# The second half of an expert layer and of a position MLP moved into the first attention steps

## The edit

The coefficients, down projections and additions of experts' tokens 512 to 1023 leave the prologue and are placed in step 0; the first scores wait for four tiles. The second stage of the position MLP is placed in steps 0 to 2, with its normalisation on GpSimd. SiLU is computed as (tanh(z/2) + 1) * z, with the half folded into the weights: tanh on ScalarE, one more operation on VectorE. Null-value products of layers 2 and 3 go to steps 3 and 4, and their null-key products to the end of the same steps. The first tile's `queries_ones` move from GpSimd to VectorE, and several orders ahead of step 0 are changed. The moved matmuls use bank 5, which the attention lends between its groups.

```diff
         m_h = scratch[:, 2560:3584].rearrange("p (s c) -> p s c", s=STEPS)
...
-        hidden = [a[:].rearrange("p r c -> p (r c)")[:, STEPS * P * i:STEPS * P * (i + 1)]
-                  for a, i in ((probs, 0), (probs, 1), (probs_t, 0), (probs_t, 1), (probs_t, 2))]
+        m_h2 = q_n[:].rearrange("p (s i) d -> p s (i d)", s=STEPS)
+        m_stage = ((m_h, m_act), (m_h2, m_h2))
+
+        def hidden(c, half):
+
+            ring, slot = (probs, 2 * c) if c < 2 else (probs_t, 2 * c - 4)
+            return ring[:, slot:slot + 2, 256 * half:256 * (half + 1)]
...
-            sp.wait_ge(m_out_sb, 2)
...
+            def normalize_positions():
+                pool.wait_ge(m_rstd_ready, 2)
+                for i in range(STEPS):
+                    pool.tensor_scalar(m_h2[:, i, :], m_h2[:, i, :], m_mv[:, i, 0:1], m_rstd[:, i:i + 1],
+                                       ALU.subtract, ALU.mult).then_inc(m_norm_ready, 1)
...
@@ -473,6 +487,7 @@
                     pool.wait_ge(attn_in, ATTN_LOADS)
                 else:
                     pool.wait_ge(late_in, LATE_LOADS)
+                    pool.wait_ge(m_out_sb, 2)
                     pool.wait_ge(tables_made, l)
                 pool.tensor_tensor(q_n[:], w_q[:, l, :].rearrange("p (h d) -> p h d", h=HEADS),
                                    null_kl[:, l:l + 1, :].to_broadcast([P, HEADS, DH]), ALU.mult
...
+                if layer == 0 and s == 0:
+                    normalize_positions()
+                if layer == 0 and s % 2 == 1 and s // 2 + 1 < ROWS:
+                    causal(s // 2 + 1)
                 if s >= 1:
                     output_rstd(Step(layer, s - 1))
                 if after.exists():
                     input_rstd(after)
-                if layer == 0 and s % 2 == 1 and s // 2 + 1 < ROWS:
-                    causal(s // 2 + 1)
                 spread_reciprocals(Step(layer, s), 0)
                 if m.exists():
                     for g in range(GROUPS):
                         queries_ones(m, g)
                 if layer == 0 and s == 0:
                     null_lengths()
-                if layer == 0 and s < LAYERS - 1:
-                    null_products(s + 1)
+                if layer == 0 and 3 <= s < LAYERS + 2:
+                    null_products(s - 2)
 
             masked = pool.to_reg(-BIG)
...
-            for g in range(GROUPS):
-                queries_ones(Step(None, 0), g)
...
-            def normalize_positions(stage):
-                act.wait_ge(m_shift_ready, stage + 1)
-                for i in range(STEPS):
+            def normalize_positions(l):
+                act.wait_ge(m_shift_ready, 1)
+                for i in range(ROWS * l, ROWS * (l + 1)):
                     act.activation(m_h[:, i, :], m_h[:, i, :], ACT.Identity, bias=m_shift[:, i:i + 1],
                                    scale=m_rstd[:, i:i + 1]).then_inc(m_norm_ready, 1)
 
-            def position_silu(stage, l):
+            def position_tanh(stage, l):
 
                 act.wait_ge(m_t_ps, 2 * stage + l + 1)
-                if stage == 1:
-                    act.wait_ge(m_h_ps, 2)
-                act.activation(m_act[:, ROWS * l:ROWS * (l + 1), :].rearrange("p s c -> p (s c)"),
-                               bank[(6, 4)[stage] + l][:], ACT.Silu,
-                               scale=m_cols[:, 2 * stage + l:2 * stage + l + 1]).then_inc(m_t_sb, 1)
+                act.wait_ge(m_scaled, 1)
+                act.activation(m_stage[stage][1][:, ROWS * l:ROWS * (l + 1), :].rearrange("p s c -> p (s c)"),
+                               bank[6 + l if stage == 0 else 5][:], ACT.Tanh,
+                               scale=m_cols[:, 2 * stage + l:2 * stage + l + 1]).then_inc(m_tanh, 1)
...
-            act.wait_ge(mlp_in, MLP_LOADS)
-            normalize_positions(0)
             act.wait_ge(router_arg, 1)
             act.activation(route[:, 1], route[:, 0], ACT.Exp, scale=0.5).then_inc(router_exp, 1)
+            normalize_positions(0)
             leaky(2)
-            position_silu(0, 0)
+            normalize_positions(1)
             leaky(3)
-            position_silu(0, 1)
+            position_tanh(0, 0)
             leaky(4)
+            position_tanh(0, 1)
             leaky(5)
...
             leaky(CHUNKS + 1)
-            act.activation(spare, ident[:, 0:1], ACT.Exp)
             input_t(first)
             raw_queries(first, 0)
             raw_queries(first, 1)
-            for j in range(CHUNKS + 2, 2 * CHUNKS):
-                leaky(j)
-            for g in range(GROUPS):
+            for g in range(2):
                 queries_t(first, g)
+            leaky(CHUNKS + 2)
+            for g in range(2, GROUPS):
+                queries_t(first, g)
+            leaky(CHUNKS + 3)
+            leaky(CHUNKS + 4)
...
-                    elif h == 1:
-                        normalize_positions(1)
-                    elif h == 4:
-                        for l in range(2):
-                            position_silu(1, l)
+                    if layer == 0 and s == 1 and h in (10, 13):
+                        position_tanh(1, (h - 10) // 3)
...
-            act.wait_ge(m_out_sb, 2)
-            spread_relative(0)
             for layer in range(LAYERS - 1):
                 for s in range(BEFORE_LOOP, BEFORE_LOOP + STEPS):
                     step(layer, s)
-                    if (layer, s) == (0, 3):
-                        spread_relative(1)
+                    if (layer, s) in ((0, 2), (0, 3)):
+                        act.wait_ge(m_out_sb, s - 1)
+                        spread_relative(s - 2)
...
+            def position_silu(stage, l):
+                dve.wait_ge(m_tanh, 2 * stage + l + 1)
+                to = m_stage[stage][1][:, ROWS * l:ROWS * (l + 1), :].rearrange("p s c -> p (s c)")
+                dve.scalar_tensor_tensor(out=to, in0=to, scalar=1.0, in1=bank[6 + l if stage == 0 else 5][:],
+                                         op0=ALU.add, op1=ALU.mult).then_inc(m_t_sb, 1)
...
             dve.wait_ge(mlp_in, MLP_LOADS)
+            link(dve.tensor_scalar(m_cols[:], m_cols[:], 0.5, None, ALU.mult))
+            for l in range(2):
+                dve.tensor_scalar(m_w1[:, l, :], m_w1[:, l, :], m_cols[:, l:l + 1], None, ALU.mult)
+                ins = dve.tensor_scalar(m_w2[:, l, :], m_w2[:, l, :], m_cols[:, 2 + l:3 + l], None, ALU.mult)
+            ins.then_inc(m_scaled, 1)
...
@@ -865,18 +886,30 @@
                 half, c = divmod(j, PAIRS)
                 dve.wait_ge(spread_ps, j + 1)
                 dve.wait_ge(hidden_made, half * CHUNKS + c + 1)
-                part = hidden[c][:, 512 * half:512 * (half + 1)]
-                dve.tensor_tensor(part, part, bank[j % 2][:], ALU.mult).then_inc(hidden_ready, 1)
+                part = hidden(c, half)
+                dve.tensor_tensor(part, part, in_two(bank[j % 2 if half == 0 else 5 - j % 2][:]), ALU.mult
+                                  ).then_inc(hidden_ready, 1)
 
             def add_experts(s):
                 dve.wait_ge(moe_ps, s + 1)
                 dve.tensor_tensor(x_res[:, s, :], x_res[:, s, :], bank[s % 2][:, 0:DIM], ALU.add
                                   ).then_inc(x_ready, 1)
 
+            def add_more_experts():
+                dve.wait_ge(moe_ps, STEPS)
+                more = x_res[:, STEPS // 2:STEPS, :]
+                dve.tensor_tensor(more, more, bank[5][:].rearrange("p (s c) -> p s c", c=DIM), ALU.add
+                                  ).then_inc(x_ready, STEPS // 2)
+
+            def queries_ones(m, g):
+                dve.wait_ge(q_ready, m.count(GROUPS, g + 1))
+                b, hs = m.c % BATCH, slice(GROUP * g, GROUP * (g + 1))
+                dve.tensor_copy(q_ones[0:DH, b, hs, :], q_stack[0:DH, b, hs, :]).then_inc(q_ones_ready, 1)
+
             def position_hidden():
                 for l in range(2):
                     dve.wait_ge(m_h_ps, l + 1)
-                    dve.tensor_tensor(m_h[:, ROWS * l:ROWS * (l + 1), :],
...
+
+            def null_outputs(l):
+                dve.wait_ge(null_out_ps, l + 1)
+                dve.tensor_copy(null_out[:, l, :], bank[6 if l == 0 else 5][0:HEADS, 0:DIM]).then_inc(null_out_sb, 1)
...
             gate_times_up(4)
+            for l in range(2):
+                position_silu(0, l)
             gate_times_up(5)
             for j in range(PAIRS):
                 times_weights(j)
-            position_hidden()
             dve.tensor_scalar(k_split[:, 1, 1], ident[:, 0:DH], 0.0, None, ALU.mult)
             null_table(0)
             add_experts(0)
             input_stats(first)
+            position_hidden()
+            input_norm(first)
             gate_times_up(CHUNKS + 1)
-            input_norm(first)
-            add_experts(1)
-            add_experts(2)
-            input_stats(Step(None, 1))
             keys_values(first)
             split_keys(first)
-            gate_times_up(CHUNKS + 2)
+            add_experts(1)
```

(225 more changed lines are left out.)

1 line of the change is left out of this document (removed).

## What the kernel has to compute

```python
# experts, with coef zero outside the top two
gp = leaky(einsum('th,ehm->etm', x, w_gate)); up = einsum('th,ehm->etm', x, w_up)
y  = sum_e coef[t, e] * einsum('etm,emh->eth', gp * up, w_down)
x  = x + y + leaky(x @ sw_gate) * (x @ sw_up) @ sw_down

# position MLP of layers 2 and 3, over pos = -n+1 .. n-1
h = silu(ln(pos @ w0 + b0, g0))
h = silu(ln(h @ w1 + b1, g1))
bias = (h @ w2 + b2)[i - j + n - 1]          # 16 x 512 x 512

# attention, three times
xn = ln(x); q = xn @ Wq; k, v = split(xn @ Wkv)   # null key and value put in front
sim = q @ k.T + bias, masked causally; out = softmax(sim) @ v @ Wout
x = x + ln(out, g_out)
```

## Where the time went without the edit

| | before |
|---|---|
| median of 3 runs | 706.35 us (704.96 to 706.66) |
| the profiled execution, time / span | 702.78 us / 701.0 us |
| mean granted TensorE clock | 0.963 |
| TensorE (PE) busy | 632.5 us, 90% |
| VectorE (DVE) busy | 523.4 us, 75% |
| ScalarE (ACT) busy | 466.3 us, 67% |
| GpSimd (POOL) busy | 313.9 us, 45% |

### Its profile

How to read it: one execution, slowest core, us unless ns; L and a number is a source line. 1 busy time by engine, 2 the same in 40 slices (tenths; PEclk the granted TensorE clock), 3 DMA queues, 4 the chain that set the end, 5 groups by cost and what they waited for, 6 DMA issues and landing times.

```text
span 701.0 us, 13811 instructions
## 1 busy us (share of the span) xinstructions
PE 632.5 (90%) x4190; PEld 470.4 (67%) x4190; DVE 523.4 (75%) x1791; ACT 466.3 (67%) x1321; POOL 313.9 (45%) x372
## 2 busy tenths in 40 slices
PE   7987876998999999888999999999788989999995
PEld 3555654776876777656776777777665777777774
DVE  3763568877877787777988887777877888898764
ACT  2535444777768787557677768778557767868762
POOL 3232335335234252754566365354655575456200
PEclk9999987999999999989999999999989999999999
DMA  7800407978966003200000000000000000000000
GB/s 170 241 1 1 121 0 184 158 81 209 199 75 241 1 1 134 108 2 0 1 2 1 2 1 1 1 1 2 1 1 6 5 0 5 5 2 6 5 2 7
DMA packets 26920, 34.82 MB, mean 50 GB/s; under 512 B 4816, under 2 KB 15440, under 8 KB 26848
## 3 DMA queue, kind: packets, MB, share of 16 engines
q1 hardware_dynamic: 21424, 25.01, 11.1%
q10 hardware_dynamic: 5424, 8.93, 10.0%
HBM read 25.03 MB, written 8.91 MB: 48 GB/s over the span
## 4 chain that ended last, share of the span: by engine, by line
PE 66%; DVE 12%; ACT 10%; issue 9%; POOL 1%; DMA 1%; ACTq 1%; DVEq 0%; POOLq 0%
PE bank L1199 53%; PE bank L1383 11%; ACT probs L681 3%; DVE probs L1014 2%; PE bank L1425 1%; ACT o_t L672 1%; DVE values L960 1%; ACT q_n L653 1%; ACT probs_t L695 1%; ACT bias L604 1%; DVE null_arg L1030 1%; DVE o_t L1051 1%; DMA m_b<-in_b_t 1%; DVE k_split L970 1%; DVE neg_max L1014 0%
## 5 line engine op out<-in xcount | busy, mean ns | idle before, releaser
L681 ACT ACTIVATE probs<-probs,neg_max 128x128 f32<-128x128 f32 (+3 forms) x384 | 214.9, 562 | 87.6 <-DVE neg_max L1014 86.3
L1014 DVE CUSTOM_DVE_ANT_0 probs<-bank,bias,neg_null 128x128 f32<-128x128 f32 (+3 forms) x384 | 202.3, 547 | 94.8 <-PE bank L1199 90.4
L1199 PE MATMUL bank<-keys,q_stack 128*128 128x128 f32 (+3 forms) x384 | 158.2, 423 | 8.2 <-issue 6.9
L695 ACT COPY probs_t<-bank 128x512 f32<-128x512 f32 (+2 forms) x216 | 110.8, 515 | 80.0 <-PE bank L1383 78.6
L1383 PE MATMUL bank<-ident,probs 128*128 128x128 f32 x960 | 155.0, 277 | 1.5 <-ACT probs_t L695 1.2
L1199 PE MATMUL bank<-probs_t,values 128*64 128x256 f32 x960 | 126.3, 393 | 11.9 <-DVE o_t L1051 6.8
L1383 PEld LDWEIGHTS bank<-ident,probs 128*128 128x128 f32 x960 | 117.7, 141 | 19.1 <-issue 1.9
L1199 PE MATMUL bank<-keys,q_ones 128*128 128x128 f32 (+3 forms) x384 | 121.6, 328 | 0.0
L1199 PEld LDWEIGHTS bank<-keys,q_stack 128*128 128x128 f32 x384 | 75.4, 196 | 38.2 <-issue 32.6
L1199 PEld LDWEIGHTS bank<-probs_t,values 128*64 128x64 f32 x960 | 61.5, 137 | 49.7 <-issue 20.8
L1199 PEld LDWEIGHTS bank<-keys,q_ones 128*128 128x128 f32 x384 | 75.3, 196 | 12.4 <-issue 12.4
(11 more groups left out here) (154 smaller groups left out, 906.5 us busy)
## 6 DMA issues: line engine op xcount, KB each, us to landing
rel_bias<-m_bias ACTq DMA_DIRECT2D x2, 4096.0 KB, 46.4
bias<-rel_bias SPq DMA_DIRECT2D x2, 4096.0 KB, 13.5
bias<-in_attn_bias SPq DMA_DIRECT2D x1, 4096.0 KB, 34.9
bias<-in_attn_bias SPq DMA_DIRECT2D x1, 3072.0 KB, 31.5
bias<-in_attn_bias SPq DMA_DIRECT2D x1, 2048.0 KB, 9.6
bias<-in_attn_bias SPq DMA_DIRECT2D x1, 1024.0 KB, 10.8
w_q<-in_w_q SPq DMA_DIRECT2D x1, 1024.0 KB, 5.5
x_res<-in_x SPq DMA_DIRECT2D x2, 256.0 KB, 5.6
```

The source lines that it names most:

```text
L681: act.activation(probs[:, i % RING, cols], probs[:, i % RING, cols], ACT.Exp, bias=neg_max[:, s % BATCH, h:h + 1], scale=-1.0, accum_out=s ...
L695: act.copy(probs_t[:, i % T_RING, 0:n * w], probs_t_bank[i % 2][:, 0:n * w]).then_inc(copied_scalar, 1)
L1014: dve.tensor_tensor_reduce(probs[:, i % RING, cols], scores_ps[i % 2][:, cols], part[:, h, :], -1.0, neg_null[:, s % BATCH, h:h + 1], ALU. ...
L1199: return pe.matmul(to, stationary, moving, start=start, stop=stop, skip_group_check=True)
```

## Measured

New time over old: 1.0112, so slower.

| | before | after |
|---|---|---|
| median of 5 runs | 704.96 us (703.1 to 706.66) | 713.19 us (708.06 to 715.15) |
| ratio, 95% interval | | 1.0112 [1.0071, 1.0154] |
| the profiled execution, time / span | 702.78 / 701.0 us | 708.06 / 706.3 us |
| mean granted TensorE clock | 0.963 | 0.961 |

The change made the kernel slower by 1.1%. Medians here are over all runs; the ratios leave out executions that the chip disturbed, so the two need not agree to the last digit. The profiled execution is the fastest of the five, so the trace shows the smaller side of the loss.

A forecast was written before the change was run, and what follows sets the result against it. It took TensorE in order to bound the kernel ahead of step 0, ScalarE step 0, and GpSimd's work to hold VectorE operations. Terms: 6 + 4 + 6 - 6 = 10 us off, giving about 696 us, range 688 to 703.

The forecast's parts named there:

- what comes back: Steps 1 to 4: two null-value products (3.8 us), null-key holds of VectorE (2.3 us each), tables, transposes, tanh; 6 us counted back.
- The slower case: 710 us if step 0 only took over the prologue's loss and moved products and bank 5 stalled steps 1 to 4; chance 0.06.
- First scores: Ahead of step 0: dropping the second half's down projections, spreads and multiplications takes 6 us off, first scores near 52 us.
- Step 0: In step 0: position normalisation (2.80 us) and activation table loads (1.28 us, a second alike) leave ScalarE's chain; 4 us off.
- VectorE operations held by GpSimd's null-key work: End of step 0 (2.35 us) and step 2 (4.57 us): VectorE no longer stands still during GpSimd's work; 6 us off.

## Looking back

### Why the prediction was wrong

**The cause of the outcome.** The kernel became slower, 713.19 us against 704.96 us, because moving the position table made a 4 MB load collide with two 4 MB copies. The table's first half is ready a step later, its copy to DRAM starts at 127.3 us instead of 108.9 us and still runs when the last attention bias load starts at 154.0 us; the second copy starts beside it. The load lands after 60.2 us instead of 34.9 us, GpSimd's causal mask for steps 6 and 7 (`causal`) waits 20.1 us for it, and step 6 starts 6.37 us later than before where step 5 had started 5.26 us earlier (a step starts with its first VectorE logits). With the second copy started after step 4 and nothing else changed, the changed kernel takes 699.44 us, 0.9878 [0.9821, 0.9935] of the time before; with the first copy alone delayed in the kernel before, that kernel takes 714.49 us, 1.0089 [1.0057, 1.0121], and its load needs 60.3 us.

**The step that failed** is the list of what comes back. The prediction took 16 us off for work that leaves the prologue and the first steps, and added 6 us for what returns in later steps: null-value products, holds of VectorE by GpSimd, tables and transposes, all engine work. It put the transfers at nothing without a word. It asked where the table's matmul and addition go, but not which transfer the table feeds. The slower case that it named, 710 us, was engine work as well (moved products and the lent bank stalling steps 1 to 4). The page before held the warning: two copies of 4 MB with 46.4 us to landing, and a bias load of 4 MB at 34.9 us where one of 2 MB took 9.6 us.

**First scores: 6 us taken off for the second half of the experts, measured 2.2.** What was to vanish did: TensorE's last piece ahead of the first scores is two down projections instead of four. But the start of that stretch came later and the stretch became serial. The last operation on the router's coefficients starts at 29.56 us instead of 27.27 us: VectorE now scales the MLP's weights first, and its first long wait, for a load of the router's inputs, ends at 12.1 us, where the one for the MLP's had ended at 10.4 us. And one order has a visible price: `add_experts` of the second tile and its statistics stand ahead of the keys' copy, for which TensorE waits 1.39 us until 46.76 us. From there it runs 8.97 us without a gap. The changed kernel's chain of waits there (start us, length us, what):

```profile
45.01 0.30 DVE x_res L895
...
46.03 0.34 DVE keys L1027
46.76 8.97 PE bank L1241 x44
55.76 0.30 DVE x_res L895
56.10 0.68 PE bank L1241 x4
```

**Step 0: 4 us taken off for ScalarE's normalisation and table loads, and 6 us for VectorE operations held by GpSimd's null-key work; measured 8.6 together.** From the start of step 0 to that of step 1 it went from 30.19 to 21.57 us. The longest of the held operations, 4.57 us at 110.57 us, stood at the end of step 1 (89.37 to 115.97 us before) and not in step 2, where the prediction put it. Step 1 stayed as long as it was (26.60 and 26.63 us): what left its end came back with the position work placed in it, and the traces do not separate the two. The normalisation and the table load are gone from ScalarE's step 0. The 128x64 null-key operation, which had taken 2.35 us alone, is short after (0.62 us for two); so is the operation of 4.57 us (0.15 us). The changed kernel's VectorE timeline (start us, length us):

```profile
87.20 0.62 DVE L928 SCALAR_TENSOR_TENSOR null_kl<-null_k,null_r,k_factor 128x64 f32<-128x64 f32 x2
87.74 1.23 DVE L1067 TENSOR_TENSOR null_arg<-neg_null,neg_max 128x8 f32<-128x8 f32 x1
88.90 0.68 DVE L1088 TENSOR_TENSOR o_t<-bank,o_t 128x512 f32<-128x512 f32 x1
89.50 1.47 DVE L997 COPY values<-kvn 128x64 f32<-128x64 f32 x1
...
103.88 0.15 DVE L1067 TENSOR_TENSOR null_arg<-neg_null,neg_max 128x8 f32<-128x8 f32 x1
```

The holds are not all gone: the 1.47 us copy of 128x64 stands beside GpSimd's `causal` (88.91 to 90.92 us), whereas the same copy at 114.71 us takes 0.18 us. The Trainium skill, "SBUF — State Buffer", section "SBUF: two separate sides", calls the port pair that GpSimd shares with some VectorE operations an exclusive lock, held for the whole instruction. The trace agrees: the copy ends at 90.97 us, 0.05 us behind `causal`.

**What comes back: 6 us counted, measured 5.6 without the DMA** (steps 2 to 4 together; the start of step 2 was 10.82 us earlier than before, that of step 5 only 5.26 us). The total is right in part by luck. The prediction's own items, 3.8 us for two null-value products and twice 2.3 us of held VectorE, make 8.4 us ahead of tables and transposes, and it does not say what it took off. The holds did not come: beside GpSimd's two null-key products (156.78 to 159.18 and 183.81 to 186.20 us) no VectorE operation takes over 0.8 us. The null-value products did, in steps 3 and 4, which became 2.95 and 2.02 us longer. The first took 3.46 us, not the 1.92 us of before, at a lower granted clock: 0.57 in the 4 us around it. The changed kernel's TensorE timeline (start us, length us), and the window 142 to 146 us (busy times of the engines, then PEclk, DMA share, GB/s):

```profile
142.49 3.46 PE L1241 MATMUL bank<-w_o,null_v_cols 128*16 128x128 f32 x16 [1.06 <-DVE o_t L1088]
168.68 1.92 PE L1241 MATMUL bank<-w_o,null_v_cols 128*16 128x128 f32 x16
```

```profile
142.00:146.00 4.00, 3.51 (x17) 2.30 (x18) 0.53 (x2) 0.56 (x3) 0.00 (x0) 0.57 0.91 98
```

So by step 5 the sum was right in sign, -5.3 us of the 10 forecast, with the first scores as its mis-sized term. The forecast of 696 us lies near the kernel with its second copy moved (699.44 us, 1.2% faster than before), not the one that was built; that this comes so near is partly luck, since the single terms did not come out as counted.

### What to carry to other kernels

When a result is made later, follow it to its last reader: a small table that feeds a 46 us copy moves the copy, and the copy meets whatever load is due then. For each large transfer write down issue, landing and need; here the load was needed at about 195 us, and with the second copy moved it landed about ten us ahead. A move of engine work and the order of the transfers that it feeds have to be tried together, since the first alone can hide a gain (here 1.2%) behind a new wait.

### What the runs showed of the hardware

In these traces a load that starts while a copy to DRAM is under way gets next to nothing for its first 12 us. DMA in 4 us windows (PEclk, DMA share and GB/s are the last three columns), first of the changed kernel, whose load started at 154.0 us while the first copy ran:

```profile
158.00:162.00 4.00, 3.97 (x24) 2.73 (x25) 3.68 (x12) 3.82 (x11) 2.67 (x4) 1.00 0.93 102
166.00:170.00 4.00, 4.00 (x35) 2.81 (x33) 2.81 (x10) 3.34 (x11) 0.81 (x1) 1.00 0.93 125
174.00:178.00 4.00, 4.00 (x32) 3.05 (x32) 3.65 (x16) 2.06 (x5) 0.55 (x1) 1.00 1.02 186
206.00:210.00 4.00, 0.67 (x6) 0.53 (x5) 0.00 (x0) 0.00 (x0) 0.00 (x0) 1.00 1.03 202
```

Then of the changed kernel with the second copy after step 4, whose load ran alone once the first copy had ended:

```profile
174.00:178.00 4.00, 4.00 (x33) 3.13 (x31) 2.69 (x12) 1.56 (x5) 0.00 (x0) 1.00 1.05 398
```

And of the kernel before, whose load started at 159.2 us, 0.36 us ahead of its copy:

```profile
162.00:166.00 4.00, 4.00 (x27) 2.96 (x28) 3.61 (x10) 2.39 (x8) 1.48 (x3) 1.00 1.04 356
174.00:178.00 4.00, 4.00 (x35) 3.13 (x32) 3.54 (x13) 3.82 (x12) 0.09 (x1) 1.00 1.02 199
```

A copy alone nearly fills the DMA engines' time (share 0.9) at about 100 GB/s, a load alone fills it at 398 GB/s, and once both run they move 180 to 200 GB/s together. In the changed kernel the rate stays at the copy's own 99 to 102 GB/s until 166 us, 12 us into the load; in the kernel before the load came first and got most of 356 GB/s. So here the transfer that started first decided, and a copy that moves only 100 GB/s takes the engines' time all the same. The Trainium skill, "DMA: Bandwidth & Descriptors", section "Issuing engines are not separate DMA queues", says that DMAs from any engine run on the same 16 DMA engines and interleave; the trace agrees from about 170 us on, and not in the first 12 us. Why the load was kept out for so long was not tried.

The granted clock fell behind the wait: in the changed kernel TensorE stood 12.0 us for step 5's last logits, had 0.56, 0.50 and 0.58 of full speed in the three windows of 5 us from 210 us on, and 1.00 from 225 us. With the second copy moved there was no such wait, and the clock stayed at 1.00 from 200 to 240 us.

The granted clock of the same stretch also differed between executions: at 300 to 320 us it was 0.67 of full speed in the changed kernel with the second copy moved, and 1.00 with `causal` put back to its old place besides. The instructions of step 9, which fills this stretch, are the same in both, and it took 26.95 against 21.72 us. 1.00 is the upper of the two levels, 2.4 GHz, and 0.67 a mean over both; TensorE's longest waits of 280 to 305 us are the same in both (1.6, 1.0 and 0.6 us). What sets the level there was not tried.
